# Linear attention with expert layers: query and key features projected once per head, cosines and sines in separate tiles whose energies accumulate, keys masked for four heads

## What was changed

Each head's eight features are projected once: two products of 128x128 in a chunk (queries, keys) instead of four, and one silu of 256 columns, not 512. The silu tile has two halves that alternate by chunk. The rotation writes the same four 128x128 parts, but they now are queries and keys times cosine for all 16 heads, and queries and keys times sine. A row group of 32 partitions holds four heads. Keys are therefore masked four times, once for each head of the quad, with the same number of elements each time; the mask tile is twice as large. An energy product has 32 rows and 128 columns of weights, where it had 32 and 64, and the cosine product and the sine product accumulate in the same place. The angles are computed for one tile, and the cosine's is had by adding half of pi.

```diff
@@ -35,7 +35,6 @@
 NT = T // P
 CH = S // P
 H, HD = 16, 8
-FEAT = 2 * HD
 G, R = 4, H // 4
 KB, KW = 4, P // 4
 BLOCKS = sum(P - KW * j for j in range(KB))
@@ -66,7 +65,7 @@
 
 CONSTS = {}
 _at = 0
-for _name, _width in (("ident", P), ("causal", BLOCKS), ("before", P), ("ones", P), ("pos", S), ("pairmask", 2), ("phase", 1), ("blockdiag", 2 * P), ("slot", SLOT_TILES), ("expert", E),
+for _name, _width in (("ident", P), ("causal", BLOCKS), ("before", P), ("ones", P), ("pos", S), ("headmask", R), ("blockdiag", P), ("slot", SLOT_TILES), ("expert", E),
                       ("minus_half", 1), ("pad", PT), ("pad_row", PT * PR), ("result", NT)):
     CONSTS[_name] = (_at, _at + _width)
     _at += _width
@@ -87,12 +86,9 @@
     put("before", p < n)
     put("ones", 1.0)
     put("pos", np.arange(S)[None, :])
-    put("pairmask", p // FEAT % 2 == np.arange(2)[None, :])
-    put("phase", np.where(p // HD % 2 == 0, np.pi / 2, 0.0))
-
-
-    put("blockdiag", np.concatenate([R * (p // 32) + 2 * a + p // FEAT % 2 == R * (n % G) + n // 32
-                                     for a in range(2)], axis=1))
+
+    put("headmask", p // HD % R == np.arange(R)[None, :])
+    put("blockdiag", p // HD == R * (n % G) + n // 32)
     put("slot", MT * np.arange(SLOT_TILES)[None, :])
     put("minus_half", -0.5)
     put("result", K * (p + P * np.arange(NT)[None, :]))
@@ -122,7 +118,7 @@
     return isinstance(n, int) and n == value
 
 
-def build(nc, x, wv_router, g1t, g2, wq2, wk2, theta2, wo, norm_rows, experts, consts, out):
+def build(nc, x, wv_router, g1t, g2, wq, wk, theta, wo, norm_rows, experts, consts, out):
 
     rows_sorted = nc.dram_tensor("rows_sorted", (ROWS, ROW), F32, kind="Internal").ap()
 
@@ -167,8 +163,8 @@
         wcat = sb("wcat", [P, CAT])
         g1t_sb = sb("g1t_sb", [HD, D])
         g2_sb = sb("g2_sb", [HD, D])
-        wqk = sb("wqk", [P, 4, P])
-        theta_sb = sb("theta_sb", [P, 2])
+        wqk = sb("wqk", [P, 2, P])
+        theta_sb = sb("theta_sb", [P, 1])
         wo_sb = sb("wo_sb", [P, D])
         norm_sb = sb("norm_sb", [P, 2, D])
         rot = sb("rot", [P, 2, S])
@@ -190,7 +186,8 @@
 
         vmask = [sb(f"vmask{c}", [P, KB, D]) for c in range(SLOTS_B)]
         roped = [sb(f"roped{c}", [P, 4, P]) for c in range(SLOTS_B)]
-        km = [sb(f"km{h}", [P, 2, KB, 2, KW]) for h in range(2)]
+
+        km = [sb(f"km{h}", [P, 2, KB, R, KW]) for h in range(2)]
         ring_w_all = sb("ring_w_all", [P, RING * WROW])
         fin = sb("fin", [P, 2 * S])
         energy_sb = [sb(f"energy_sb{u}", [P, ENERGY]) for u in range(2)]
@@ -307,7 +304,7 @@
 
             load_x(0)
             sp.dma_start(cst[:], consts).then_inc(consts_loaded, 16)
-            sp.dma_start(theta_sb[:], theta2).then_inc(theta_loaded, 16)
+            sp.dma_start(theta_sb[:], theta).then_inc(theta_loaded, 16)
             for b in range(1, 3):
                 load_x(b)
             sp.dma_start(g1t_sb[:], g1t).then_inc(gates_loaded, 16)
@@ -315,7 +312,7 @@
             sp.dma_start(wcat[:, 2 * D:CAT], wv_router[:, D:D + E]).then_inc(router_loaded, 16)
             for b in range(3, X_RING):
                 load_x(b)
-            for dst, src in ((wcat[:, 0:D], wv_router[:, 0:D]), (wqk[:, 0:4:2, :], wq2), (wqk[:, 1:4:2, :], wk2),
+            for dst, src in ((wcat[:, 0:D], wv_router[:, 0:D]), (wqk[:, 0, :], wq), (wqk[:, 1, :], wk),
                              (wo_sb[:], wo), (norm_sb[:], norm_rows)):
                 sp.dma_start(dst, src).then_inc(weights_loaded, 16)
 
@@ -554,7 +551,7 @@
                 m = CH * b + c
                 wait(pe, silu_ready, m)
                 wait(pe, xt_loaded[c], 16 * (b + 1))
-                for i in range(4):
+                for i in range(2):
                     mm = pe.matmul(QK_BANK[:, i * P:(i + 1) * P], wqk[:, i, :], xt[c][:], start=True, stop=True)
                 mm.then_inc(qk_done, 1)
 
@@ -567,12 +564,12 @@
                 wait(pe, energy_ready, 2 * m)
                 wait(pe, masked_ready, m + 1)
                 for j in range(KB):
-                    for g in range(G):
-                        rows = slice(32 * g, 32 * g + 32)
-                        for a in range(2):
-                            mm = pe.matmul(bank[g][64 * a:64 * a + 64, span(j)],
-                                           km[c % 2][rows, a, j, :, :].rearrange("p x m -> p (x m)"),
-                                           roped[c][rows, 2 * a, KW * j:P], start=True, stop=True)
+                    for a in range(2):
+                        for g in range(G):
+                            rows = slice(32 * g, 32 * g + 32)
+                            mm = pe.matmul(bank[g][:, span(j)], km[c % 2][rows, a, j, :, :].rearrange("p r m -> p (r m)"),
+                                           roped[c][rows, 2 * a, KW * j:P], start=(a == 0), stop=(a == 1),
+                                           skip_group_check=True)
                 mm.then_inc(energy_done, 1)
 
             def out_proj(t, c):
@@ -753,18 +750,20 @@
 
             def silus(b, c):
                 m = CH * b + c
+                half = slice(2 * (c % 2), 2 * (c % 2) + 2)
                 wait(act, qk_done, m + 1)
-                wait(act, roped_ready, m)
-                act.activation(silu[:].rearrange("p i s -> p (i s)"), QK_BANK, ACT.Silu).then_inc(silu_ready, 1)
+                wait(act, roped_ready, m - 1)
+                act.activation(silu[:, half, :].rearrange("p i s -> p (i s)"), QK_BANK[:, 0:2 * P],
+                               ACT.Silu).then_inc(silu_ready, 1)
 
             def mask_keys(b, c):
                 m = CH * b + c
                 wait(act, roped_ready, m + 1)
                 wait(act, energy_done, m - 1)
-                for x in range(2):
-                    op = act.activation(km[c % 2][:, :, :, x, :],
+                for r in range(R):
+                    op = act.activation(km[c % 2][:, :, :, r, :],
                                         roped[c][:, 1:4:2, :].rearrange("p a (j m) -> p a j m", m=KW), ACT.Copy,
-                                        scale=const("pairmask")[:, x:x + 1])
+                                        scale=const("headmask")[:, r:r + 1])
                 op.then_inc(masked_ready, 1)
 
             def copy_vg(b, c):
@@ -908,21 +907,22 @@
 
             def angles(i):
 
+                sines, turns0 = rot[:, 1, :], turns[:, 1, :]
                 wait(dve, rot_step, i)
-                if i < 2:
-                    op = dve.tensor_scalar(rot[:, i, :], const("pos"), theta_sb[:, i:i + 1], None, ALU.mult)
+                if i == 0:
+                    op = dve.tensor_scalar(sines, const("pos"), theta_sb[:, 0:1], None, ALU.mult)
+                elif i == 1:
+                    op = dve.tensor_scalar(turns0, sines, float(1 / (2 * np.pi)), magic, ALU.mult, ALU.add)
                 elif i == 2:
-                    op = dve.tensor_scalar(turns, rot[:], float(1 / (2 * np.pi)), magic, ALU.mult, ALU.add)
-                elif i == 3:
-                    op = dve.tensor_scalar(turns, turns, magic, None, ALU.subtract)
-                elif i < 7:
-                    op = dve.scalar_tensor_tensor(out=rot[:], in0=turns, scalar=-(part1, part2, part3)[i - 4], in1=rot[:],
+                    op = dve.tensor_scalar(turns0, turns0, magic, None, ALU.subtract)
+                elif i < 6:
+                    op = dve.scalar_tensor_tensor(out=sines, in0=turns0, scalar=-(part1, part2, part3)[i - 3], in1=sines,
                                                   op0=ALU.mult, op1=ALU.add)
+                elif i == 6:
+                    op = dve.tensor_scalar(rot[:, 0, :], sines, float(np.pi / 2), None, ALU.add)
                 elif i == 7:
-                    op = dve.tensor_scalar(rot[:], rot[:], const("phase"), None, ALU.add)
+                    op = dve.tensor_scalar(turns, rot[:], float(np.pi), -two_pi, ALU.is_gt, ALU.mult)
                 elif i == 8:
-                    op = dve.tensor_scalar(turns, rot[:], float(np.pi), -two_pi, ALU.is_gt, ALU.mult)
-                elif i == 9:
                     op = dve.tensor_tensor(rot[:], rot[:], turns, ALU.add)
                 else:
                     dve.tensor_scalar(rot[:], rot[:], pi32, -pi32, ALU.min, ALU.max).then_inc(angles_ready, 1)
@@ -1035,7 +1035,7 @@
                 wait(dve, o_done, m - 3)
                 by_half = [P, 2, 2, P]
                 dve.tensor_tensor(roped[c][:].rearrange("p (a i) s -> p a i s", a=2),
-                                  silu[:].rearrange("p (a i) s -> p a i s", a=2),
+                                  silu[:, 2 * (c % 2):2 * (c % 2) + 2, :].unsqueeze(1).broadcast_to(by_half),
                                   rot[:, :, c * P:(c + 1) * P].unsqueeze(2).broadcast_to(by_half), ALU.mult
                                   ).then_inc(roped_ready, 1)
 
@@ -1043,8 +1043,8 @@
                 wait(dve, state_done, (CH - 1) * b + c + 1)
                 wait(dve, o_done, CH * b + c)
 
```

(22 more changed lines are left out.)

## What the kernel has to compute

```python
# x: (16, 512, 128) float32; 16 heads of 8 features; 12 experts, 3 chosen per token
def attn(x, Wq, Wk, Wv, Wo, G1, G2, gamma, beta, theta):
    q, k, v = split(silu(x @ Wq)), split(silu(x @ Wk)), split(x @ Wv)   # (b, h, n, 8)
    q, k = lrpe(q, theta), lrpe(k, theta)     # [t * cos(theta * pos), t * sin(theta * pos)]: 16 features
    energy = einsum('bhnd,bhmd->bhnm', q, k) * tril(ones((n, n)))
    out = einsum('bhnm,bhmd->bhnd', energy, v)
    out = out.transpose(0, 2, 1, 3).reshape(b, n, d) @ Wo
    out = out * sigmoid(x @ G1 @ G2)
    return layernorm(out) * gamma + beta      # eps 1e-5

def ffn(x, Wg, Wup, bup, Wdown, bdown):
    topw, sel = top_k(x @ Wg, 3)
    cw = scatter(softmax(topw), sel)                       # weight of each expert
    y = gelu(x @ Wup[e] + bup[e]) @ Wdown[e] + bdown[e]    # exact gelu, 512 hidden
    return sum_e cw[e] * y[e]

xn = layernorm(x)
result = x + attn(xn, ...) + ffn(xn, ...)
```

## The kernel as it stood

| | |
|---|---|
| time, median of 3 runs (lowest, highest) | 839.05 us (837.87, 839.23) |
| profiled execution: time, span | 838.22 us, 836.4 us |
| busy in the span: TensorE, VectorE, ScalarE, GpSimd | 748.8, 468.6, 374.1, 491.1 us |
| mean granted clock of TensorE | 0.946 |
| chain that ended last: PE, DMA, DVE, POOL, ACT | 81%, 8%, 6%, 3%, 1% |
| 130 to 220 us: PE, DVE, ACT busy; granted clock | 89.92, 60.35, 45.43 us; 1.00 |
| 310 to 360 us: PE, DVE, ACT busy; granted clock | 49.85, 33.44, 25.27 us; 1.00 |

### One profiled run, no edit

One profiled execution on the slowest core, in us unless ns is written; L12 is line 12 of the kernel. 1 busy time (PEld: TensorE's weight loads), 2 busy tenths in 40 slices (PEclk: granted clock), 3 DMA queues, 4 the chain that ended last, 5 costly groups with the idle time before them and its releaser, 6 DMA issues.

```text
span 836.4 us, 30480 instructions
## 1 busy us (share of the span) xinstructions
PE 748.8 (90%) x10982; PEld 691.1 (83%) x10982; DVE 468.6 (56%) x1375; ACT 374.1 (45%) x971; POOL 491.1 (59%) x595
## 2 busy tenths in 40 slices
PE   2897999999999999959999999999999999999400
PEld 2886989889899989858999999999999999999400
DVE  5967766676666666653444444444444444443286
ACT  4774445555454555524444444444444444444100
POOL 4423877787768777608656566665666656656400
PEclk9966999999999999979999999999999999999855
DMA  6622433333333333345777777877787777775399
GB/s 194 191 101 64 139 97 94 96 79 95 95 90 82 93 97 90 86 147 204 243 234 234 236 246 235 246 235 237 225 263 241 246 234 248 238 244 180 103 379 349
DMA packets 151425, 151.20 MB, mean 181 GB/s; under 512 B 50640, under 2 KB 128352, under 8 KB 151392
## 3 DMA queue, kind: packets, MB, share of 16 engines
q1 hardware_dynamic: 137760, 121.69, 48.8%
q0 software_dynamic: 13632, 29.09, 9.8%
HBM read 109.07 MB, written 41.65 MB: 180 GB/s over the span
## 4 chain that ended last, share of the span: by engine, by line
PE 81%; DMA 8%; DVE 6%; POOL 3%; issue 1%; ACT 1%; SPq 1%; POOLq 0%; DVEq 0%; ACTq 0%
PE bank L696 21%; PE bank L685 10%; PE e_banks L685 10%; PE e_banks L573 8%; PE bank L558 7%; PE bank L644 5%; DMA big<-y_rows 4%; PE bank L563 4%; PE bank L651 3%; PE bank L639 3%; PE e_banks L675 3%; PE bank L627 2%; PE bank L581 2%; DMA route_buf<-rows_sorted 2%; PE e_banks L549 1%; POOL out_rstd L431 1%
## 5 line engine op out<-in xcount | busy, mean ns | idle before, releaser
L511 POOL DMA_INDIRECT y_rows<-route_buf x216 | 211.1, 977 | 67.8 <-issue 65.2
L498 POOL DMA_INDIRECT rows_sorted<-big,pos_slot x192 | 187.5, 976 | 61.3 <-issue 60.5
L696 PEld LDWEIGHTS bank<-ring_w_all,energy_sb 128*128 128x128 f32 x1728 | 209.8, 192 | 5.5
L696 PE MATMUL bank<-ring_w_all,energy_sb 128*128 128x128 f32 x1728 | 210.2, 275 | 0.0
L1145 DVE TENSOR_TENSOR route_buf<-bank,ring_w_all 128x256 f32<-128x256 f32 x108 | 45.8, 424 | 220.0 <-PE bank L696 220.0
L842 ACT ACTIVATE energy_sb<-e_banks,ring_w_all 128x256 f32<-128x256 f32 x216 | 90.6, 471 | 118.3 <-PE e_banks L685 117.2
L842 ACT ACTIVATE energy_sb<-bank,ring_w_all 128x256 f32<-128x256 f32 x216 | 90.5, 471 | 111.6 <-PE bank L685 110.5
L1018 DVE TENSOR_TENSOR energy_sb<-e_banks,cst 128x640 f32<-128x640 f32 x128 | 99.5, 819 | 53.1 <-PE e_banks L573 50.0
L685 PE MATMUL e_banks<-silu,ring_w_all 128*128 128x256 f32 x432 | 103.5, 383 | 0.0
L685 PE MATMUL bank<-silu,ring_w_all 128*128 128x256 f32 x432 | 102.3, 380 | 0.0
L685 PEld LDWEIGHTS e_banks<-silu,ring_w_all 128*128 128x128 f32 x432 | 78.8, 192 | 8.7
(11 more groups left out here) (119 smaller groups left out, 885.9 us busy)
## 6 DMA issues: line engine op xcount, KB each, us to landing
ring_w_all<-experts SPq DMA_DIRECT2D x108, 578.0 KB, 3.8
route_buf<-rows_sorted SPq DMA_DIRECT2D x108, 130.0 KB, 3.1
big<-y_rows SPq DMA_DIRECT2D x16, 768.0 KB, 8.3
ring_w_all<-x SPq DMA_DIRECT2D x16, 256.0 KB, 2.8
kept_T<-ring_w_all SPq DMA_DIRECT2D x16, 256.0 KB, 2.1
xt<-kept_T SPq DMA_DIRECT2D x64, 64.0 KB
kept_v<-v_sb SPq DMA_DIRECT2D x64, 64.0 KB
vmask<-kept_v SPq DMA_DIRECT2D x256, 16.0 KB
```

The source lines that it names most:

```text
L498: pool.indirect_dma_start(rows_sorted, bass.IndirectOffsetOnAxis(pos_slot[:, k, t:t + 1], 0), big_rows[:, t, :], None).then_inc(scattered, 16)
L511: pool.indirect_dma_start(y_rows, bass.IndirectOffsetOnAxis(ring_x[j][:, c, D:D + 1].bitcast(U32), 0), ring_y[j][:, c, :], None).then_inc( ...
L696: mm = pe.matmul(bank[6 + j % 2][:, c * D:(c + 1) * D], hid[j % 2][:, f, c * P:(c + 1) * P], ring_w[j][:, W_DOWN + f * D:W_DOWN + (f + 1) ...
```

## Measured

New time over old: 1.0354, so slower.

The changed kernel takes 868.61 us (866.74 to 873.43, 4 runs) against 838.70 us; the ratio is 1.0354, 95% interval 1.0326 to 1.0382.

What follows compares the result with a forecast made beforehand. The prediction took TensorE as nearly always busy in attention, with ScalarE's added masks using up most of the projection's saving. From 839 us, less 10 for attention, plus 6 for wider weight loads, it reached 835 us, range 820 to 858.

Steps and rivals of the forecast that it cites:

- the price of the energy products: Attention, TensorE: 64 energy instructions a chunk, now 128 columns wide, cost little more; 0.1 us a chunk allowed, 6 us.
- the four row groups running together: Energies on TensorE: some four and a half products run side by side, so doubled width costs little.
- its estimate for 64 products one after another: Energies of a chunk: 80 columns on average take about 0.075 us, 64 products 4.8 us, against 1.05 us seen.
- The way to the slower side: Energies: slower wide weight loads or lost half-width overlap, 0.4 us a chunk, 26 us, ending at 855 us; slower: 0.36.
- The projection's saving: Query and key projection on TensorE, halved from 1.06 us: 0.53 us a chunk, at most 34 us, most given back.
- the gain that was to remain if the energies stayed cheap: Attention: after ScalarE's masks take most of the saving back, 0.6 us a batch remains, about 10 us in 16 batches.
- ScalarE's two added masks: ScalarE, between key copy and output copy: four masks instead of two, 0.81 us more; silu returns about 0.2 us.
- the slack: ScalarE's output copy waits for TensorE in 32 of 42 chunks, 17.5 us in all, 0.42 us a chunk.

## Looking back

### Why the prediction was wrong

It said 835 us, in a range of 820 to 858, and slower with a chance of 0.36. The kernel took 868.6 us.

**The step that failed was the price of the energy products.** The energies of a chunk of 128 tokens are 64 TensorE instructions. The prediction took their old 1.05 us as "the four row groups running together", concluded that twice the weight columns cost little, and allowed 0.1 us a chunk. They take 0.94 us a chunk more, 1.99 us; their busy time rose from 72.3 to 129.4 us. That is the main cause of the slowdown. When only these products were made 128 columns wide in the kernel before, it took 905.4 us instead of 842.9, a ratio of 1.0743; when they alone were put back to 64 columns in two halves and the old order in the changed kernel, which leaves out the energies of half the heads, it took 836.1 us, a ratio of 0.9951 to the kernel before.

**Two things make up the 0.94 us, and the prediction's reading of the rows held both to cost little.**

- Width. In the changed kernel with 64 weight columns instead of 128 (half the heads left out, all products in one column half), the energies took 1.43 us; with 128 columns, in the same order, 1.99 us: 0.56 us. The loads start in fours. With 128 weight columns a four started every 112 ns, whether 128, 96, 64 or 32 columns moved; with 64 weight columns it took 109 and 83 ns for 128 and 96 moving columns, and 58 ns for 64 and for 32. So the wider weights cost time where few columns move, and with four fours a quarter that is 4 x (3 + 29 + 54 + 54) = 560 ns, about the whole of the 0.56 us. The Trainium skill, "TensorE: Matmul & The Clock Gate", section "LDWEIGHTS (loading the stationary operand)", gives about P / 1.2 ns for P columns, whatever the rows. By that, as an estimate, 128 columns cost 107 ns and 64 columns 53 ns, and a four no more if its loads run side by side in the four row groups, which the trace does not show outright. The pace is near it, 112 and 58 ns a four; the recorded length of one load is longer, 189 and 133 ns in the mean, though the difference, 56 ns, fits.
- Lost sharing. In the old shape the two products of a row group (32 of the 128 partitions) went to two column halves of the array. Sending both to the same half, and there to the same addresses, in the kernel before, nothing else changed, took the energies from 1.05 to 1.58 us, and the kernel from 842.9 to 866.4 us (one run). The new order of instructions, together with accumulation, won back 0.15 us of these 0.53 (1.43 against 1.58). The Trainium skill, "TensorEngine Tiling (Array Packing)", section "Key Properties", says that different tiles can load and multiply in parallel; this run fits it, with 1.05 us in two halves and 1.58 us in one. No run tells the shared half from the shared addresses.

0.53 - 0.15 + 0.56 = 0.94 us. The prediction divided 4.8 us, its estimate for 64 products one after another, by 1.05 us, got four and a half at a time, and read it as the four row groups. With both products of a row group in one half the same division gives 4.8 / 1.58 = 3.0: the row groups alone did not reach the old pace. The Trainium skill, "TensorEngine Tiling (Array Packing)", section "Available Configurations", has eight tiles of 32x64 in the array and four of 32x128; the 1.05 us with two halves and the 1.58 us with one fit that.

**The way to the slower side was the right one, with too small a size.** The prediction named wider loads and lost overlap of the half-width pairs as its way to a slower kernel, but at 0.4 us a chunk, 26 us, where the runs show 0.94; its 855 us lay 14 us short.

**The projection's saving was right as work and wrong as time.** The query and key projection shrank by 0.45 us a chunk (1.06 to 0.61), where 0.53 was forecast. In the changed kernel this pays for half of what the energies cost more. But the gain that was to remain if the energies stayed cheap, 10 us of attention, does not exist: with the changed projection and the energies in their old shape the attention lasted 294.4 us against 294.5 before. From 130 to 350 us of that run TensorE was busy for 200.8 us of 220, where before it was busy for 219.7: the saving became idle time. The chain of waits names a bound just under TensorE's pace that the prediction did not look at. In each chunk the sync engine loads the transposed rows, stores the values, waits for them to land and issues four loads of them. Between 200 and 340 us of that run this engine's queue, the landing of its stores and its issue time were 96% of the chain, and the weight loads of TensorE's state products idled 18.7 us in 26 places. The kernel before already took 294.5 / 63 = 4.7 us from one chunk's energies to the next. With 64-column energies in one half, the sync engine's round took 4.5 to 5.1 us from one load of the rows to the next (280 to 299 us). That this queue is the bound is read from the chains; no run made it shorter, so it's not shown by experiment.

**ScalarE's two added masks.** That they turn the slack into a wait was right: the output projection's waits for the output copy went from 4.2 us to 19.4 us in the whole execution. With cheaper energies they were no large cause: with 64-column weights in one half, four masks and two masks took 842.2 and 841.0 us, ratios 0.9983 and 0.9977 to before. With the energies in their old shape the attention took 294.4 us with four and 294.2 us with two, though the kernel took 4.8 us less with two (836.1 and 831.3 us), which its attention doesn't explain. How many of those 15 us the changed kernel itself would get back was not run.

**The sum as measured.** Energies +57.1 us of busy time, projection 73.2 to 42.8 us, -30.4, waits for ScalarE about +15: 41.7 us, against 36.0 us by which the stretch of the energies grew; what makes up the difference wasn't isolated. Less 6.5 us by which the stretch began earlier and 1.2 us behind it, that makes the 28.3 us between the spans of the two traces (836.4 and 864.7 us); the medians differ by 29.9 us. The 6.5 us are no gain of the change that a run shows: with nothing changed ahead of the energies they began at 60.9 and at 66.9 us in two other runs.

### What to carry to other kernels

The cost of many small products is not told by their count: look at how many tiles of the array they leave free for each other and at how many weight columns each must load. Halving the projection while doubling the weight columns of 64 small instructions, which took away their second half of the array too, cost twice what it saved. When a row shows more than four at a time and there are four row groups, ask what else ran side by side before changing the shape. And before booking a saving on the busiest engine, measure how far the next bound is: here it was at no distance, by all signs a queue of small transfers, which the chain of waits names only once TensorE has less work.

### What the runs showed of the hardware that was not expected

Two 64-column products of one row group, in different column halves, run so closely that 16 instructions with 128 moving columns start within 163 ns; in the same half and at the same addresses they need 382 ns.

With four row groups in turn, 128 weight columns hold four loads to 112 ns whatever moves, and 64 weight columns to 58 ns; with 128 moving columns the widths hardly differ (112 and 109 ns). Wider weights are nearly free there and cost about twice the time at 64 or 32 moving columns.

Pairs of one row group in sequence cost 2.21 us where alternating row groups cost 1.99 us, for the same 64 instructions of 128 columns, even with accumulation in the second case.
